# Small LoRA loads first, GpSimd's attention operands during the down products, retention's scores one chunk ahead of its outputs

## Chip, core and metric

The kernel runs on one core of a Trainium2 chip. The metric is the device time of one execution in microseconds (us), and the median of several executions is compared. The core's engines are TensorE (PE in the rows; its weight loads are PEld), VectorE (DVE), ScalarE (ACT), GpSimd (POOL) and SyncE (SP). Each runs its own instructions in order and waits on semaphores.

## What is computed

Four blocks follow one another on 1024 tokens of width 256, each with a residual and a layer norm: a retention block, a feed-forward block with 4-bit weights and a LoRA term, an attention block with 32 heads, and a mixture of 32 experts. The change touches the first two and what is made ready for the third.

```python
# retention, 8 heads, chunks of the sequence, q = x Wq + bq and so on
attn  = einsum(qi, ki) * D                   # decayed scores inside a chunk
out   = attn @ vi + (qi * cross_scale) @ S   # inner + cross
S     = chunk_decay * S + (ki * kv_scale).T @ vi
# feed forward
w_up   = ((w_up_q - 7.5) * scale).T
y1 = x1 @ w_up + b_up + x1 @ w_up_lora_a @ w_up_lora_b
x2 = relu(y1)
y2 = x2 @ w_down + b_down + x2 @ w_down_lora_a @ w_down_lora_b
```

## The kernel before

All of this is in `first_stages`, whose blocks of instructions are written by hand for each engine; what is written first on an engine runs first. fp32 operands of large products are split into a high and a low part (suffixes `_h`, `_l`), and a product is three matmuls (L55, L56, L57). ScalarE makes the high part and VectorE or GpSimd the low one.

**Opening.** SyncE issues all loads but four: `wqk`, `xT` and `bqk` (L363 to L365), then `wkv`, the constants, `x_tok`, and then the feed-forward weights (`ffn.load`) and the attention operands (`operands.load_first`). ScalarE issues the four small LoRA loads (`ffn.load_lora`: `lora_a` and `lora_b` of the up weight, then of the down weight). All four count on one semaphore, and TensorE's first instruction waits for all of them (L381). It then makes the LoRA products of four pieces of the up weight (L287), and after them the eight products of q and k (n = 0 to 7), which need `wqk_lo` and `xT_lo`. ScalarE waits for `wqk`, `xT` and `bqk` together (L503) and makes the high parts, VectorE the low ones.

**Retention loop.** The sequence has 8 chunks of 128 tokens (c = 0 to 7), with two buffers of `kv`, `aT`, `qgT`, `kg` and `state`. On TensorE a chunk is: [LoRA product of one piece of the down weight, L292, in chunks 3 to 6], state product (L438), cross product with the state (L446), outputs (L450, needs `aT` of this chunk), scores of chunk c + 1 (L420), and the k and v projection of chunk c + 2 (L55 to L57). On VectorE: decayed scores `aT` (L624), bias of k and v of chunk c + 1 (L617), masked state product (L629), state update (L635), one piece of the feed-forward weight out of 4 bits (L302), in chunks 3, 5 and 7 two scalings by the norm (L214), then the residual on the outputs (L647) and the norm's moments (L197, L199). GpSimd scales k and q (L560, L565), adds the LoRA product to a weight piece (`weights_full`, L571), makes low parts (`weights_low`, L575) and the reciprocal roots of the norm (`pool_rstd`). ScalarE copies LoRA products out of PSUM (`lora_copy`, L513) and makes the high parts (`weights_hi`, L517). Pieces 0 to 3 are the up weight, 4 to 7 the down weight. The last four high parts are made during the first up products, the last four low parts right after the loop. The up weight's parts lie in half 1 of `wset_h` and `wset_l`, the down weight's in `f_w1h` and `f_w1l`.

**Feed forward.** Two halves of 512 tokens (th = 0, 1): 8 up products each (TensorE; VectorE adds the bias and clips, L663; ScalarE makes `hid_h`, VectorE `hid_l`, L654), then 4 down products of 24 matmuls each, on whose results VectorE makes the norm. After low parts 4 to 7, GpSimd goes straight on with `operands.prepare_first`: six operations on the attention's cos and sin tables (L169), high and low part of the first k/v weights (L171, L173) and of the first query and output weights (L178, L180; half 0 of `wset_h` and `wset_l`). The four roots of the feed-forward norm stand behind all that. The attention block starts when the last transposed rows are split, behind a meeting of all engines.

## Time and profile before

| | us |
|---|---|
| median of 3 runs | 1148.94 |
| lowest and highest of them | 1148.51, 1151.74 |
| profiled execution, its own time | 1147.5 |
| span of its trace | 1145.7 |
| from the span's start to the first product of q and k | 15.90 |
| retention loop, first decayed scores to last moments | 33.12 to 84.14 |
| first TensorE instruction of the attention block | 147.75 |

TensorE is busy for 1042.1 us (91%) of the span, VectorE for 68%, ScalarE for 53%, GpSimd for 54%. The chain view follows the end of the program and says nothing on the first 150 us, so the first stages are read from the timeline of each engine: when an instruction starts, how long it takes, how long its engine was idle before it and what ended that. The "PEclk" column of the stretch view is the clock granted to TensorE as a share of 2.4 GHz: 1.00 is 2.4 GHz and 0.50 is 1.2 GHz.

### The profile page before, as it was taken

The numbers are of one execution on the slowest core, as the hardware profiler recorded it, in microseconds if no ns is written. First come the engines' busy times: TensorE is split into PE (matmuls) and PEld (weight loads), VectorE is DVE, ScalarE is ACT, GpSimd is POOL, SyncE is SP. The second block draws the span as 40 slices with busy tenths as digits, with TensorE's granted clock in tenths as the row PEclk, the third lists the DMA queues.
The fourth block names the chain that finished last, engine by engine and source line by source line (L and its number), as shares of the span: only waits on it lengthen the run. The fifth ranks groups of instructions, "written<-read, shape, count | busy, mean of one in ns | idle before, by whom it ended". The sixth has DMA issues, their size and how long they took to land. (4 is left out here: it accounts for less than half of the span.)

```text
span 1145.7 us, 22999 instructions
## 1 busy us (share of the span) xinstructions
PE 1042.1 (91%) x6376; PEld 908.3 (79%) x6376; DVE 778.5 (68%) x1808; ACT 610.5 (53%) x1777; POOL 614.0 (54%) x681
## 2 busy tenths in 40 slices
PE   6997958999999998999999999999999998679990
PEld 4876856888888887888888788888888886579980
DVE  1788747776777776776776676677777774455676
ACT  4112226666666665666666556666666664136541
POOL 0558236555566565556656564666565553155076
PEclk9899979999999999999999999999999999569995
DMA  9930010021011102110111201111110111189983
GB/s 281 323 120 1 1 55 19 20 66 29 20 20 56 29 19 69 29 20 20 56 29 20 68 20 29 20 57 20 29 20 23 25 20 28 55 308 401 404 279 92
DMA packets 55340, 91.73 MB, mean 80 GB/s; under 512 B 15104, under 2 KB 33536, under 8 KB 54048
## 3 DMA queue, kind: packets, MB, share of 16 engines
q1 hardware_dynamic: 41776, 72.24, 21.8%
q10 hardware_dynamic: 10352, 9.47, 2.4%
q0 software_dynamic: 3072, 8.39, 2.3%
q8 instruction: 58, 0.95, 0.3%
q14 instruction: 82, 0.67, 0.2%
HBM read 79.59 MB, written 18.74 MB: 86 GB/s over the span
## 5 line engine op out<-in xcount | busy, mean ns | idle before, releaser
L1064 ACT ACTIVATE a_probs<-ps,a_nbias 128x128 f32<-128x128 f32 (+7 forms) x256 | 192.8, 753 | 152.7 <-DVE a_nbias L1178 151.5
L1178 DVE CUSTOM_DVE_ANT_0 ps<-ps,a_mask,a_nqrs 128x128 f32<-128x128 f32 (+7 forms) x256 | 207.2, 822 | 61.4 <-issue 38.0
L1190 DVE TENSOR_TENSOR a_pT_l<-ps,a_pT_h 128x512 fp32r<-128x512 f32 x288 | 185.2, 685 | 90.9 <-ACT a_pT_h L1074 90.9
L936 POOL TENSOR_TENSOR a_qsum<-a_qrot 128x512 f32<-128x512 f32 x64 | 82.1, 1282 | 233.7 <-DVE a_qrot L828 233.7
L1074 ACT ACTIVATE a_pT_h<-ps 128x512 fp32r<-128x512 f32 x288 | 159.7, 619 | 11.4 <-PE ps L1335 10.5
L1335 PE MATMUL ps<-ident,a_probs 128*128 128x128 f32 x1152 | 155.1, 275 | 3.6 <-DVE a_pT_l L1190 2.7
L55 PE MATMUL ps<-a_kT_h,a_qT_h 128*128 128x512 f32 (+3 forms) x384 | 132.7, 346 | 14.3 <-issue 5.5
L1335 PEld LDWEIGHTS ps<-ident,a_probs 128*128 128x128 f32 x1152 | 130.6, 141 | 16.4 <-DVE a_pT_l L1190 6.4
L57 PE MATMUL ps<-a_kT_h,a_qT_l 128*128 128x512 f32 (+3 forms) x384 | 133.7, 348 | 0.0
L56 PE MATMUL ps<-a_kT_l,a_qT_h 128*128 128x512 f32 (+3 forms) x384 | 133.7, 348 | 0.0
L55 PE MATMUL ps<-a_pT_h,a_v_h 128*128 128x512 f32 x288 | 126.2, 438 | 0.0
L56 PE MATMUL ps<-a_pT_l,a_v_h 128*128 128x512 f32 x288 | 113.8, 395 | 0.0
L57 PE MATMUL ps<-a_pT_h,a_v_l 128*128 128x512 f32 x288 | 113.8, 395 | 0.0
L950 POOL TENSOR_TENSOR a_oT<-a_oT,a_recip 128x512 f32<-128x512 f32 x64 | 99.6, 1556 | 17.3 <-ACT a_oT L1111 11.7
L55 PEld LDWEIGHTS ps<-a_kT_h,a_qT_h 128*128 128x128 f32 x384 | 72.9, 190 | 34.8 <-issue 13.1
L961 POOL TENSOR_TENSOR a_oT_l<-a_oT,a_oT_h 128x512 fp32r<-128x512 f32 x64 | 85.1, 1330 | 9.6 <-POOL a_oT_h L957 8.2
L1111 ACT ACTIVATE a_oT<-ps 128x512 f32<-128x512 f32 x64 | 38.4, 600 | 87.9 <-PE ps L57 87.2
L56 PEld LDWEIGHTS ps<-a_kT_l,a_qT_h 128*128 128x128 f32 x384 | 72.8, 190 | 12.9
L55 PE MATMUL ps<-a_wset_h,a_oT_h 128*128 128x256 f32 x256 | 77.9, 304 | 5.5 <-POOL a_oT_l L961 4.9
L1042 ACT ACTIVATE a_square<-ps 128x128 f32<-128x128 f32 x256 | 67.0, 280 | 24.7 <-DVE a_qrot L828 23.8
L57 PEld LDWEIGHTS ps<-a_kT_h,a_qT_l 128*128 128x128 f32 x384 | 73.0, 190 | 8.4
L1158 DVE TENSOR_TENSOR a_qrot<-ps,a_cosw 128x512 f32<-128x512 f32 x64 | 44.1, 689 | 48.8 <-PE ps L57 36.8
(267 smaller groups left out, 2498.4 us busy)
## 6 DMA issues: line engine op xcount, KB each, us to landing
m_w<-in_m_w SPq DMA_DIRECT2D x63, 384.0 KB, 15.1
a_recip<-recip_rows SPq DMA_DIRECT2D x64, 256.0 KB, 4.0
a_wset<-in_a_wset SPq DMA_DIRECT2D x8, 1024.0 KB, 6.4
y_rows<-in_c_zero SPq DMA_DIRECT2D x1, 8064.0 KB, 33.0
y_rows<-m_yb ACTq DMA_DIRECT2D x63, 128.0 KB, 7.7
r_xT<-in_xT SPq DMA_DIRECT2D x1, 1024.0 KB
x_tok<-in_x SPq DMA_DIRECT2D x1, 1024.0 KB, 10.4
f_quant<-in_f_up_q SPq DMA_DIRECT2D x1, 1024.0 KB, 13.2
```

The source lines that it names most:

```text
L55: pe.matmul(out, w_h, x_h, start=start, stop=False)
L56: pe.matmul(out, w_h, x_l, start=False, stop=False)
L57: return pe.matmul(out, w_l, x_h, start=False, stop=stop)
L936: pool.tensor_tensor(qsum[:], qrot[:, 0, :], qrot[:, 1, :], ALU.add).then_inc(q_sum, 1)
L950: pool.tensor_tensor(oT[:].rearrange("p (h q) -> p h q", h=SET), oT[:].rearrange("p (h q) -> p h q", h=SET), recip[:].rearrange("p (q h) - ...
L961: pool.tensor_tensor(oT_l[:, s % 2, :], oT[:], oT_h[:, s % 2, :].bitcast(F32), ALU.subtract)\
L1042: act.activation(square[:, s % 2, h, :], ps[:, 4, h * HD:(h + 1) * HD], ACT.Square, accum_out=qss[:, s % 2, h:h + 1]).then_inc(q_sq, 1)
L1064: act.activation(probs[:, s % 2, h, 0:L], score_bank(s, h), ACT.Exp, scale=-1.0, bias=nbias[:, s % 2, h:h + 1], accum_out=total[:, s % 2, ...
L1074: act.activation(pT_h[:, u % FBUF, :], turn_bank(("p", s, kt)), ACT.Copy).then_inc(pT_hi, 1)
L1178: dve.tensor_tensor_reduce(out=score_bank(s, hh), in0=score_bank(s, hh), in1=mask[:, S - L:S], scale=nqrs[:, s % 2, hh:hh + 1], scalar=-MA ...
L1190: dve.tensor_tensor(pT_l[:, u % FBUF, :], turn_bank(("p", s, kt)), pT_h[:, u % FBUF, :].bitcast(F32), ALU.subtract).then_inc(pT_lo, 1)
L1335: end = pe.transpose(turn_bank(("p", s, kt))[:, h * P:(h + 1) * P], probs[:, s % 2, h, kt * P:(kt + 1) * P], ident)
```

## The change

1. The two LoRA loads of the up weight are issued first on SyncE's queue, with a semaphore of their own, and TensorE's first instruction waits for these two. `wqk` and `xT` are issued by ScalarE. The LoRA loads of the down weight follow `x_tok` on SyncE's queue.
2. TensorE's chunk becomes: [LoRA product, now in chunks 2 to 5], state product, cross product, scores of c + 1, projection of c + 2, outputs. VectorE makes k and v of chunk c + 2 at the end of chunk c, and the decayed scores of c + 1 before the outputs of c. The 4-bit step runs one piece earlier. State, scores and k/v have two buffers in both kernels.
3. All eight weight pieces are finished in the loop or right behind it. The up weight lies in half 0 of `wset_h` and `wset_l`, the down weight in half 1; `f_w1h` and `f_w1l` are gone.
4. GpSimd waits for the last up product of the first half (`up_mm` 8) before the tables, then makes two roots of the norm, waits for the last up product of the second half (`up_mm` 16), and makes the k/v and first weight parts there, with the other two roots between and behind them.

```diff
-            pe.wait_ge(ffn.lora_loaded, 16 * 4)
+            pe.wait_ge(ffn.lora_loaded[0], 16 * 2)
...
-            sp.dma_start(wqk[:], d["r_wqk"].rearrange("(k p) n -> p k n", p=P)).then_inc(qk_loaded, 16)
-            sp.dma_start(xT[:], d["xT"].rearrange("(k p) n -> p k n", p=P)).then_inc(qk_loaded, 16)
+            ffn.load_lora(sp, d, 0)
...
+            ffn.load_lora(sp, d, 1)
             ffn.load(sp, d)
...
-            ffn.load_lora(act, d)
+            act.dma_start(wqk[:], d["r_wqk"].rearrange("(k p) n -> p k n", p=P)).then_inc(qk_loaded, 16)
+            act.dma_start(xT[:], d["xT"].rearrange("(k p) n -> p k n", p=P)).then_inc(qk_loaded, 16)
...
-        w_h = [operands.wset_h[:, 1, :, :], sb("w1h", [P, FT, D], F32R)]
-        w_l = [operands.wset_l[:, 1, :, :], sb("w1l", [P, FT, D], F32R)]
+        w_h, w_l = ([pair[:, 0, :, :], pair[:, 1, :, :].rearrange("p a (f n) -> p (a f) n", n=D)]
+                    for pair in (operands.wset_h, operands.wset_l))
...
-        LATE = {3 + n - EARLY: n for n in range(EARLY, 8)}
+        LATE = {2 + n - EARLY: n for n in range(EARLY, 8)}
+        FULL = {c: (0, 1) if c == 1 else (c,) for c in range(1, NT)}
...
# GpSimd, in the loop and behind it
                 if c >= 1:
-                    weights_full(c - 1)
-                if 2 <= c < 6:
+                    for n in FULL[c]:
+                        weights_full(n)
+                if c >= 2:
                     weights_low(c - 2)
             rnorm.pool_rstd(pool, 3)
-            weights_full(7)
-            for n in range(4, 8):
-                weights_low(n)
-            operands.prepare_first(pool)
-            for p in range(4):
-                fnorm.pool_rstd(pool, p)
+            weights_low(6)
+            weights_low(7)
+            pool.wait_ge(up_mm, FT)
+            operands.prepare_tables(pool)
+            fnorm.pool_rstd(pool, 0)
+            fnorm.pool_rstd(pool, 1)
+            pool.wait_ge(up_mm, NHALF * FT)
+            operands.prepare_kv(pool)
+            operands.prepare_set(pool, 0)
+            operands.prepare_set(pool, 1)
+            fnorm.pool_rstd(pool, 2)
+            operands.prepare_set(pool, 2)
+            operands.prepare_set(pool, 3)
+            fnorm.pool_rstd(pool, 3)
```

TensorE in a retention chunk with a LoRA product, the kernel before. `f_lora_b`, `f_lora_a` are the LoRA factors, `r_kg` the scaled k, `r_qgT` the scaled q, `r_aT` the decayed scores.

```order
L292 MATMUL ps<-f_lora_b1,f_lora_a1 128x256 x2
L438 MATMUL ps<-r_kv,r_kg 128x128 x2
L446 MATMUL ps<-r_state,r_qgT 128x128 x2
L450 MATMUL ps<-r_kv,r_aT 128x32 x8
L420 MATMUL ps<-r_qkT 128x128 x8
L55 MATMUL ps<-r_wkv_h,xT_h 128x512
```

The same chunk on TensorE in the changed kernel:

```order
L296 MATMUL ps<-f_lora_b1,f_lora_a1 128x256 x2
L444 MATMUL ps<-r_kv,r_kg 128x128 x2
L452 MATMUL ps<-r_state,r_qgT 128x128 x2
L425 MATMUL ps<-r_qkT 128x128 x8
L55 MATMUL ps<-r_wkv_h,xT_h 128x512
...
L465 MATMUL ps<-r_kv,r_aT 128x32 x8
```

The outputs (`r_aT`) moved behind the next chunk's scores and the projection; nothing was added or taken away.

VectorE in a retention chunk, the kernel before:

```order
L624 TENSOR_TENSOR r_aT<-ps,r_decay 128x1024
L617 TENSOR_TENSOR r_kv<-ps,r_bkv 128x256 x2
L629 TENSOR_TENSOR r_fresh<-ps,r_blockdiag 128x256
L635 SCALAR_TENSOR_TENSOR r_state<-r_state,r_chunk_gain,r_fresh 128x128 x2
L302 SCALAR_TENSOR_TENSOR f_scale0<-f_quant0,f_scale0 128x512
L647 TENSOR_TENSOR x_tok<-ps,x_tok 128x256
```

The same on VectorE in the changed kernel:

```order
L650 TENSOR_TENSOR r_fresh<-ps,r_blockdiag 128x256
L656 SCALAR_TENSOR_TENSOR r_state<-r_state,r_chunk_gain,r_fresh 128x128 x2
L306 SCALAR_TENSOR_TENSOR f_scale0<-f_quant0,f_scale0 128x512
L640 TENSOR_TENSOR r_aT<-ps,r_decay 128x1024
L672 TENSOR_TENSOR x_tok<-ps,x_tok 128x256
L200 BN_STATS rn_stats<-x_tok 128x6
L202 BN_AGGR rn_mv<-rn_stats 128x2
L633 TENSOR_TENSOR r_kv<-ps,r_bkv 128x256 x2
```

The decayed scores are those of the next chunk now, and k and v those of the chunk after that.

GpSimd behind the retention loop, the kernel before (`a_cosw`, `a_sinw` are the attention's tables, `a_wkv` and `a_wset` its first weights, `fn_` the feed-forward norm):

```order
L571 TENSOR_TENSOR f_scale1<-f_lora_w,f_scale1 128x512
L575 TENSOR_TENSOR f_w1l<-f_scale1,f_w1h 128x512 x4
L169 TENSOR_TENSOR a_cosw<-a_cosw,a_normw 128x1024
...
L171 CAST a_wkv_h<-a_wkv 128x512
L173 TENSOR_TENSOR a_wkv_l<-a_wkv,a_wkv_h 128x512
...
L207 TENSOR_SCALAR fn_var<-fn_mv 128x2
```

The same on GpSimd in the changed kernel:

```order
L582 TENSOR_TENSOR a_wset_l<-f_scale1,a_wset_h 128x512 x2
L169 TENSOR_TENSOR a_cosw<-a_cosw,a_normw 128x1024
...
L210 TENSOR_SCALAR fn_var<-fn_mv 128x2
...
L173 CAST a_wkv_h<-a_wkv 128x512
L175 TENSOR_TENSOR a_wkv_l<-a_wkv,a_wkv_h 128x512
L181 CAST a_wset_h<-a_wset 128x512
L183 TENSOR_TENSOR a_wset_l<-a_wset,a_wset_h 128x512
```

Two low parts stand ahead of the tables in place of one addition and four low parts, and the first roots of the norm stand ahead of the k/v weights.

## Rows read from the trace of the kernel before

**Rows 1.** Stretches: length, PE, PEld, DVE, ACT, POOL busy us (instructions), clock, DMA, GB/s.
```profile
0.00:12.00 12.00, 3.22 (x4) 1.50 (x5) 1.83 (x2) 4.21 (x5) 0.79 (x7) 1.00 0.83 274
48.00:61.50 13.50, 13.50 (x56) 10.45 (x55) 7.72 (x16) 1.86 (x3) 6.75 (x7) 0.50 0.99 321
84.20:105.70 21.50, 14.61 (x73) 11.40 (x71) 19.12 (x21) 7.97 (x14) 17.39 (x12) 1.00 0.00 1
```

**Rows 2.** Timeline, opening: start us, us, engine, line, operation [idle before].
```profile
8.78 7.19 PE L287 MATMUL ps<-f_lora_b,f_lora_a 16*128 16x512 f32 x8 [8.78 <-DMA f_lora_b<-in_f_down_b]
9.08 1.06 ACT L504 ACTIVATE r_wqk_h<-r_wqk 128x1024 fp32r<-128x1024 f32 x1 [5.17 <-DMA r_bqk<-in_r_bqk]
...
11.31 2.35 DVE L604 TENSOR_TENSOR xT_l<-r_xT,xT_h 128x1024 fp32r<-128x1024 f32 x2
...
15.90 0.80 PE L55 MATMUL ps<-xT_h,r_wqk_h 128*128 128x512 f32 x1
```

**Rows 3.** DMA issues, 0 to 200 us: KB each, us from issue to landing.
```profile
f_lora_b<-in_f_up_b ACTq DMA_DIRECT2D x1, 64.0 KB, 4.3
```

**Rows 4.** Timeline of VectorE in the retention loop: decayed scores of chunks 0, 2, 3, 5; last moments.
```profile
33.12 1.22 DVE L624 TENSOR_TENSOR r_aT<-ps,r_decay 128x1024 f32<-128x1024 f32 x1 [1.39 <-PE ps L420]
...
43.91 1.19 DVE L624 TENSOR_TENSOR r_aT<-ps,r_decay 128x1024 f32<-128x1024 f32 x1
...
48.75 1.19 DVE L624 TENSOR_TENSOR r_aT<-ps,r_decay 128x1024 f32<-128x1024 f32 x1
...
66.61 1.19 DVE L624 TENSOR_TENSOR r_aT<-ps,r_decay 128x1024 f32<-128x1024 f32 x1
...
83.96 0.18 DVE L199 BATCH_NORM_AGGREGATE rn_mv<-rn_stats 128x2 f32<-128x6 f32 x1
```

**Rows 5.** Timeline of TensorE in the retention loop, chunks without LoRA product.
```profile
38.45 0.61 PE L438 MATMUL ps<-r_kv,r_kg 128*128 128x128 f32 x4
...
43.28 0.61 PE L438 MATMUL ps<-r_kv,r_kg 128*128 128x128 f32 x4
...
45.16 1.97 PE L450 MATMUL ps<-r_kv,r_aT 128*128 128x32 f32 x16 [0.82 <-DVE r_aT L624]
```

**Rows 6.** Timeline of TensorE in the retention loop, chunks with LoRA product.
```profile
67.73 1.13 PE L292 MATMUL ps<-f_lora_b,f_lora_a 16*128 16x256 f32 x4
...
73.82 1.12 PE L292 MATMUL ps<-f_lora_b,f_lora_a 16*128 16x256 f32 x4
```

**Rows 7.** Timeline of TensorE, up products and down products.
```profile
90.78 0.63 PE L224 MATMUL ps<-ident,x_tok 128*128 128x128 f32 x4 [2.67 <-DVE x_tok L214]
...
98.04 0.50 PE L55 MATMUL ps<-xT_h,a_wset_h 128*128 128x512 f32 x1 [1.01 <-DVE f_hid L663]
...
102.94 0.38 PE L55 MATMUL ps<-f_w1h,f_hid_h 128*128 128x256 f32 x1 [1.06 <-DVE f_hid_l L654]
```

**Rows 8.** Timeline of TensorE, later: first down product, last transposes of FFN.
```profile
105.70 0.39 PE L55 MATMUL ps<-f_w1h,f_hid_h 128*128 128x256 f32 x1 [2.14 <-DVE f_hid_l L654]
...
130.15 0.66 PE L224 MATMUL ps<-ident,x_tok 128*128 128x128 f32 x4 [1.99 <-DVE x_tok L214]
```

**Rows 9.** Timeline of VectorE beside GpSimd in the first up products.
```profile
88.01 2.63 DVE L214 TENSOR_SCALAR x_tok<-x_tok,rn_mv,rn_rstd 128x256 f32<-128x256 f32 x2
...
101.98 3.67 DVE L654 TENSOR_TENSOR f_hid_l<-f_hid,f_hid_h 128x512 fp32r<-128x512 f32 x2
```

**Rows 10.** Timeline of GpSimd: low parts, tables, k/v weights, roots of the norm.
```profile
87.42 3.07 POOL L575 TENSOR_TENSOR f_w1l<-f_scale,f_w1h 128x512 fp32r<-128x512 f32 x2 [0.91 <-ACT f_w1h L517]
...
96.12 2.83 POOL L169 TENSOR_TENSOR a_cosw<-a_cosw,a_normw 128x1024 f32<-128x1024 f32 x1
...
108.16 0.60 POOL L171 CAST a_wkv_h<-a_wkv 128x512 fp32r<-128x512 f32 x1
...
118.14 0.22 POOL L207 TENSOR_SCALAR fn_var<-fn_mv 128x2 f32<-128x2 f32 x1
...
143.56 0.22 POOL L207 TENSOR_SCALAR fn_var<-fn_mv 128x2 f32<-128x2 f32 x1 [4.67 <-DVE fn_mv L199]
```

69 lines of the change are left out of this document (41 added, 28 removed).

## The prediction

> **What bounds the kernel now.** The change lies in the first 148 us of a span of 1145.7 us; the attention and expert blocks keep their instructions. I read the stretch view first, to find where TensorE is busy and at which clock, then each engine's timeline for what ended its idle time. Three places stand out. In the opening, TensorE's first instruction waits until 8.78 for the last of four LoRA loads, works on LoRA products for 7.19 us, and starts the q/k products at 15.90, though the low part of the first half of `xT`, half of the 2.35 us that begin at 11.31, is there at 12.5 [rows 2]. In the retention loop, 33.12 to 84.14 (51.0 us), a chunk takes 4.84 us on VectorE when nothing disturbs it (43.91 to 48.75), and two chunks from 48.75 to 66.61 take 17.86 [rows 4]; the granted clock is 0.50 (1.2 GHz) from 48.0 to 61.5, with TensorE busy all the time [rows 1]. It fell after a chunk in which TensorE had stood for 0.82 us at the outputs, for the decayed scores [rows 5]. From 84.2 to 105.7 TensorE works for 14.61 us of 21.5 and VectorE for 19.12 [rows 1]: the waits are 2.67, 1.01, 1.06 and 2.14 us, each for VectorE [rows 7, 8].
>
> **The opening.** The pair of up LoRA loads, issued at 1.21, landed 4.3 us later [rows 3], at 5.5; it is the last down load that TensorE waits for until 8.78 [rows 2]. With the first pair alone, TensorE ends its LoRA products at 5.5 + 7.2 = 12.7. The other condition is `xT`: its chain from the landing to the first low part took 12.5 - 9.08 = 3.4 us [rows 2]. Were the landing unchanged, the q/k products would begin at 12.7, which is 3.2 us earlier. But `wqk` and `xT` no longer stand ahead of everything on one queue: they are on ScalarE's, while SyncE's brings 1.4 MB of `wkv`, `bkv` and constants at once. The trace has no two full queues side by side at this place. The lower bound is a landing as before; the upper one is an even share until twice 1.57 MB are through, near 11.6 us since 12 us x 274 GB/s = 3.29 MB had moved by 12.0 [rows 1], thus q/k at 15.0, 0.9 earlier. I take a landing at 10.1, nearer to the unchanged one since the first things on SyncE's queue are small, and q/k at 13.5: **-2.4 us** (-3.2 to -0.9). If the clock rises as long after the first q/k product as now, all that follows moves by as much. The down LoRA loads stand behind 1 MB of `x_tok` now and are needed some 25 us later, in chunk 2; they cost two issues ahead of the 4-bit weights, whose first user ran without a wait.
>
> The Trainium skill ("DMA: Bandwidth & Descriptors", Queues, rings and completion order) says that each DMA engine takes turns between queues, a whole packet at a time. By that rule splitting the loads over two issuers delays `xT` by what SyncE's packets hold. The first rival works this out from rows; that four LoRA loads of 160 KB together took until 8.78 beside SyncE's bulk [rows 2] agrees with taking turns.
>
> **The retention loop.** No instruction is added or dropped. Before, outputs of c wait for the scores of c to be decayed, and the scores of c + 1 come behind the outputs, so each engine stands where the other is late. After, each has what it needs from a chunk earlier. So a chunk takes the longer of two sums. TensorE: 43.28 - 38.45 = 4.83 us without a LoRA product [rows 5] and 73.82 - 67.73 = 6.09 with one [rows 6]. VectorE: 4.84 [rows 4], plus 0.65 in three chunks for scalings, plus about 0.5 where GpSimd holds it up, 5.3 to 6.0. I walk through it from the point 33.1. Chunk 0 still has its parts in a row, decayed scores 1.2, scores 0.7, projection 1.4, outputs 1.9, and ends at 38.3. Chunk 1: 4.9. Chunk 2: 6.2. Chunks 3 to 5: 6.1 each, TensorE bound. Chunk 6 with eight transposes: 5.8. Chunk 7, no scores and no projection: 3.5. Residual and moments of it: 1.2. That ends at 38.3 + 4.9 + 6.2 + 18.3 + 5.8 + 3.5 + 1.2 = 78.2, against 84.14: **-5.9 us**. All of it hangs on the clock: the two chunks at 1.2 GHz cost 17.86 - 2 x 6.09 = 5.7 us now, and the walk has none. Bounds: 0 (the clock falls again, and the order gives nothing else) to -8. The wait for LoRA copies is new in its place: TensorE's projection waits for ScalarE's copy, which stands behind `weights_hi`, which waits for GpSimd's `weights_full`, which stands behind `gains`. In the walk the copy is ready 0.7 us before TensorE asks in chunk 3, 1.5 and more in the others; so it costs nothing, and this is the rival on the slower side.
>
> **First up and down products.** Now VectorE's operations on SBUF alone stretch when GpSimd is at work: two scalings 2.63 us, from 88.01 until GpSimd's pair of low parts, 3.07 us from 87.42, is over [rows 10]; two low parts of the hidden rows 3.67 from 101.98 [rows 9]. Before, GpSimd makes four low parts and then the tables (from 96.12) beside the up products. After, two low parts are left (2.6 us, right behind the last moments) and the tables start with `up_mm` 8. The wait of 2.67 before the last rnorm transposes becomes about 1.5, that of 1.01 goes, and those of 1.06 and 2.14 shrink, but do not vanish: the tables' first piece of 2.8 us starts just when the last two low parts of the hidden rows are due. What is late next is exactly these: I count 1.6 us of the 3.2 as left. Sum: 1.2 + 1.0 + 1.6 = 3.8, of which I take **-3.2 us** (-5 to -1), since VectorE's own work on each up product is next to bind.
>
> **Second half.** The tables take 12.0 us (96.12 to 108.16) [rows 10], and the second up products need a norm root only 5 products after their start, so the roots behind the tables are in time. The k/v and weight parts, 10.0 us (108.16 to 118.14) [rows 10], move to `up_mm` 16, at about 127.6 on the old clock. There VectorE still has three low parts, three scalings and the sum with the bias to do, of which TensorE waits for the last scaling (1.99 us now) [rows 8]. Each can be held up by a GpSimd piece; those are five high parts of 0.60 and five low parts of (10.0 - 3.0) / 5 = 1.4. Lower bound 0, upper bound two low parts, 2.8: **+1.8 us**, nearer to two than to none, since two lie on the way but each may be half over when VectorE comes. The end: GpSimd is through with all of it at 127.6 + 10.0 + a root of 1, about 138.6, or 143 with its wait for the third root; the last root is due at 143.56 [rows 10]. So nothing is added there, and the cover is 0.5 to 5 us; were it gone, the attention block would start later by just what is lacking.
>
> **Sum.** -2.4 - 5.9 - 3.2 + 1.8 = -9.7 us. Against the profiled execution's own 1147.5 that gives 1137.8. That execution was 1.4 us below the median of the three runs, 1148.94, so I expect a median of **1139.2 us**. 0.3% of it, 3.4 us, is about what a measurement of this kernel can tell from no change.
>
> **Rivals.** (a) `xT` is starved: ScalarE's queue gets no more than SyncE's, and SyncE's later, larger loads join in. With the landing at 11.6 the opening gives 0.9 instead of 2.4: 1140.7. With a landing at 14 it loses 1.5: 1143. For it: four tiny loads took until 8.78 beside one full queue [rows 2]. Against: what stands first on SyncE's queue is small.
> (b) The clock falls once more inside the loop. For it: the kinds of product are the same, the LoRA products come a chunk earlier, and idle time of 0.4 to 0.5 us is left in chunks 0 and 1, where VectorE is the longer. Against: from 67.73 on the same products ran with LoRA products and hardly a wait, 6.09 us a chunk [rows 6], which they only can at the full clock. It would cost the 5.7 us again: 1145.
> (c) Slower than before: GpSimd's chain paces the loop. Per chunk it has two gains (together as wide as one low part, 1.4 us), an addition and a low part (2.8) and in three chunks a root (about 1), 4.2 to 5.2 us as estimates from the 1.4 above, and each piece can wait for VectorE. From k and v of a chunk over gains, root, addition, ScalarE's high part and copy, projection and outputs back to k and v two chunks on I count 10.4 us, against 12.2 that TensorE needs for two chunks. It decides from 1.8 us more delay in two chunks. At 3 us lost in each of five chunks, 15 in all, the time is 1139.2 + 15 = 1154.2. Against: beside a VectorE at work a pair of low parts took 3.07 us [rows 10], 0.3 more than two times 1.4.
> (d) The change moves waits without shortening anything, because VectorE is the bound in the loop with or without the order, and the second half gives back what the first gains: 1147.
>
> **Chances.** Forecast, 1133 to 1142: 0.54. (a) in its strong form, 1142 to 1144: 0.10. (b) 1143 to 1147: 0.20. (c) above 1152: 0.06, with smaller delays than reckoned counted to (d). (d) 1145.5 to 1151: 0.10. The range from 1133 to 1146 leaves out (c), most of (d) and the end of (b), under 0.2. Faster by more than 0.3% (below 1145.5): forecast, (a) and most of (b), 0.81. Within 0.3%: 0.13. Slower: 0.06.
>
> **What would show it.** The q/k products begin near 13.5; ScalarE's first high part starts near 10 and no later than 11.6. The loop lasts 45 to 46 us, its LoRA chunks 6.1, with TensorE almost never waiting for the decayed scores, and the clock at 1.00 in it. The wait before the rnorm transposes is under 2 us; the first down product's waits are together under 2. The wait before the fnorm transposes in the second half is 3 to 4.5 us in place of 1.99. The attention block begins at 138 us in place of 147.75. I am wrong if the clock is at 0.50 in the loop for over 5 us, if ScalarE's copies hold the projections, or if the attention and expert blocks, which I take as unchanged, differ by more than 2 us.

## The result, and the profile after

| | before | after |
|---|---|---|
| median, first comparison | 1148.94 (5 runs, 1148.14 to 1151.74) | 1140.69 (5 runs, 1139.11 to 1143.37) |
| median, second comparison, another chip | 1147.11 (29 runs) | 1144.97 (12 runs) |
| profiled execution, first comparison | 1147.5, span 1145.7 | 1141.33, span 1139.5 |

The ratio is 0.9924 (95% interval 0.9903 to 0.9944) in the first comparison and 0.9977 (0.9959 to 0.9996) in the second, so the change makes the kernel faster in both: by 0.76% in one and 0.23% in the other, and the two intervals together leave 0.04% to 0.97%. They do not overlap; what lies between them is taken up below.

The profiles put the change's own effect between the first product and the start of the attention block. Stretches of the changed kernel (columns as in [rows 1]):

```profile
0.00:12.00 12.00, 6.40 (x8) 2.49 (x8) 2.80 (x3) 5.17 (x7) 0.80 (x7) 1.00 0.78 283
...
21.00:135.00 114.00, 104.99 (x695) 90.21 (x694) 86.71 (x152) 24.01 (x39) 57.55 (x58) 0.91 0.44 128
...
42.20:45.60 3.40, 3.40 (x27) 2.76 (x26) 3.33 (x9) 0.66 (x2) 2.38 (x4) 0.55 1.36 572
...
49.00:52.40 3.40, 3.40 (x27) 2.81 (x25) 2.84 (x7) 0.60 (x1) 2.35 (x3) 0.56 1.08 379
...
62.60:66.00 3.40, 3.40 (x24) 2.74 (x26) 2.77 (x8) 0.60 (x1) 2.78 (x4) 0.57 0.94 304
...
79.60:83.00 3.40, 3.40 (x16) 3.30 (x16) 1.03 (x3) 0.52 (x1) 0.22 (x1) 0.50 0.02 5
...
84.20:105.70 21.50, 18.58 (x98) 15.20 (x98) 17.61 (x24) 5.54 (x9) 10.28 (x6) 0.94 0.00 0
```

and of the kernel before, the one stretch that was not shown:

```profile
21.00:135.00 114.00, 102.81 (x670) 86.62 (x669) 83.06 (x147) 25.18 (x41) 59.53 (x59) 0.93 0.46 128
```

Up to 12.0 the queues moved 283 GB/s instead of 274, and TensorE was busy for 6.40 us instead of 3.22 [rows 1]. From 84.2 to 105.7 it was busy for 18.58 us instead of 14.61. But over 21 to 135 the mean granted clock is 0.91 instead of 0.93: the clock, 0.50 for 13.5 us in a row before, now goes down to 1.2 GHz for 3.4 us each near 42, 49 and 63 and for some 10 us from 77 on. That is about 20 us at 1.2 GHz in this stretch; before it was 17, the other 3.4 us near 106.

ScalarE and TensorE in the changed kernel, timeline, opening:

```profile
8.11 1.06 ACT L511 ACTIVATE r_wqk_h<-r_wqk 128x1024 fp32r<-128x1024 f32 x1 [5.08 <-DMA r_bqk<-in_r_bqk]
```
```profile
5.60 7.19 PE L291 MATMUL ps<-f_lora_b,f_lora_a 16*128 16x512 f32 x8 [5.60 <-DMA f_lora_b<-in_f_up_b]
12.72 0.80 PE L55 MATMUL ps<-xT_h,r_wqk_h 128*128 128x512 f32 x1
...
18.43 0.51 PE L56 MATMUL ps<-xT_l,r_wqk_h 128*128 128x512 f32 x1
```

At the last of these lines the q/k products go over from 0.63 us each to 0.40. In the kernel before, the line is this one:

```profile
20.33 0.56 PE L56 MATMUL ps<-xT_l,r_wqk_h 128*128 128x512 f32 x1
```

TensorE in the loop and behind it: outputs of chunks 0 to 7 (L465), the cross product of chunk 7 (L452), then what waits in the feed-forward block:

```profile
33.78 1.87 PE L465 MATMUL ps<-r_kv,r_aT 128*128 128x32 f32 x16
...
39.02 1.87 PE L465 MATMUL ps<-r_kv,r_aT 128*128 128x32 f32 x16
...
46.64 1.87 PE L465 MATMUL ps<-r_kv,r_aT 128*128 128x32 f32 x16
...
54.23 1.87 PE L465 MATMUL ps<-r_kv,r_aT 128*128 128x32 f32 x16
...
60.33 1.87 PE L465 MATMUL ps<-r_kv,r_aT 128*128 128x32 f32 x16
...
67.94 1.87 PE L465 MATMUL ps<-r_kv,r_aT 128*128 128x32 f32 x16
...
72.77 1.87 PE L465 MATMUL ps<-r_kv,r_aT 128*128 128x32 f32 x16
77.09 1.19 PE L452 MATMUL ps<-r_state,r_qgT 128*128 128x128 f32 x4 [2.45 <-DVE x_tok L672]
78.08 3.46 PE L465 MATMUL ps<-r_kv,r_aT 128*128 128x32 f32 x16
...
89.53 0.63 PE L227 MATMUL ps<-ident,x_tok 128*128 128x128 f32 x4 [0.78 <-DVE x_tok L217]
...
100.58 0.39 PE L55 MATMUL ps<-a_wset_h,f_hid_h 128*128 128x256 f32 x1 [1.08 <-DVE f_hid_l L681]
...
102.26 0.39 PE L55 MATMUL ps<-a_wset_h,f_hid_h 128*128 128x256 f32 x1 [1.05 <-DVE f_hid_l L681]
...
126.06 0.66 PE L227 MATMUL ps<-ident,x_tok 128*128 128x128 f32 x4 [3.07 <-DVE x_tok L217]
```

VectorE at the same places:

```profile
30.36 1.22 DVE L640 TENSOR_TENSOR r_aT<-ps,r_decay 128x1024 f32<-128x1024 f32 x1
...
31.95 0.61 DVE L656 SCALAR_TENSOR_TENSOR r_state<-r_state,r_chunk_gain,r_fresh 128x128 f32<-128x128 f32 x2
...
43.75 1.08 DVE L656 SCALAR_TENSOR_TENSOR r_state<-r_state,r_chunk_gain,r_fresh 128x128 f32<-128x128 f32 x2
...
72.12 2.76 DVE L656 SCALAR_TENSOR_TENSOR r_state<-r_state,r_chunk_gain,r_fresh 128x128 f32<-128x128 f32 x2
74.80 0.68 DVE L306 SCALAR_TENSOR_TENSOR f_scale<-f_quant,f_scale 128x512 f32<-128x512 int32 x1
75.40 1.21 DVE L640 TENSOR_TENSOR r_aT<-ps,r_decay 128x1024 f32<-128x1024 f32 x1
76.54 0.41 DVE L672 TENSOR_TENSOR x_tok<-ps,x_tok 128x256 f32<-128x256 f32 x1
...
82.50 0.18 DVE L202 BATCH_NORM_AGGREGATE rn_mv<-rn_stats 128x2 f32<-128x6 f32 x1
...
98.50 3.70 DVE L681 TENSOR_TENSOR f_hid_l<-f_hid,f_hid_h 128x512 fp32r<-128x512 f32 x2
```

and GpSimd:

```profile
72.18 1.26 POOL L578 TENSOR_TENSOR f_scale<-f_lora_w,f_scale 128x512 f32<-128x512 f32 x1
73.41 1.32 POOL L582 TENSOR_TENSOR a_wset_l<-f_scale,a_wset_h 128x512 fp32r<-128x512 f32 x1
...
97.48 2.50 POOL L169 TENSOR_TENSOR a_cosw<-a_cosw,a_normw 128x1024 f32<-128x1024 f32 x1 [11.22 <-PE ps L57]
99.94 3.40 POOL L169 TENSOR_TENSOR a_sinw<-a_sinw,a_normw 128x512 f32<-128x512 f32 x2
...
122.62 0.86 POOL L173 CAST a_wkv_h<-a_wkv 128x512 fp32r<-128x512 f32 x1 [9.10 <-PE ps L57]
...
139.15 0.22 POOL L210 TENSOR_SCALAR fn_var<-fn_mv 128x2 f32<-128x2 f32 x1 [0.32 <-DVE fn_mv L202]
...
143.30 0.10 POOL L921 MEMSET a_power<- 128x8 f32 x1 [3.14 <-POOLq L312]
```

The last of these lines is GpSimd's first instruction of the attention block; before, it stood at 147.71. Between fixed points of the two profiles:

| stretch | before | after | difference |
|---|---|---|---|
| start to first q/k product | 15.90 | 12.72 | -3.18 |
| to the first decayed scores | 17.22 | 17.64 | +0.42 |
| retention loop, to the last moments' end | 51.02 | 52.32 | +1.30 |
| to the first down product | 15.40 | 14.55 | -0.85 |
| to the first fnorm transposes of the second half | 28.03 | 25.16 | -2.87 |
| to the attention block | 20.14 | 20.91 | +0.77 |
| all up to there | 147.71 | 143.30 | -4.41 |
| the rest of the span | 998.0 | 996.2 | -1.8 |

The opening and the first up and down products are shorter, the second half is a little longer, and the loop, from which more than half of the gain was to come, is longer too.

### The profile page after: what moved, and what is told of

Its sections match the earlier page's. It is cut to its first block and busy times, and to the rows that moved or that the text cites. A ratio compares the mean times of both kernels' runs of the same rounds, so it can differ in the third digit from the quotient of the medians.

```text
span 1139.5 us, 23013 instructions
## 1 busy us (share of the span) xinstructions
PE 1042.0 (91%) x6376; PEld 909.0 (80%) x6376; DVE 780.2 (68%) x1808; ACT 610.5 (54%) x1777; POOL 612.9 (54%) x681
## 6 DMA issues: line engine op xcount, KB each, us to landing
x_tok<-in_x SPq DMA_DIRECT2D x1, 1024.0 KB, 10.1
```

## The experiments

Each row's two medians are from one chip: the rows e1_open to e4_open_pool share one, a_again to e7_gates another, the last four a third. Rows of different chips are compared with care, since the changed kernel itself has 0.9924 on one and 0.9977 on another. The ratio is estimated together with its interval and is not the quotient of the two medians: it lies up to 0.0013 from that, and for e11_new_best, where the quotient is 0.9937, 0.0020. "Loop" (first scores on TensorE to the end of the last moments), "clock" (mean granted, 21 to 135 us, from the stretch view) and "attention" (GpSimd's first instruction of that block) are from the one profiled execution. "All runs" is the clock over the whole span, mean of all runs of the kernel, less that of the runs of before beside it, in thousandths; the standard error of such a difference is 0.8 to 1.9.

| kernel | median (runs) | before (runs) | ratio, 95% | loop | clock | attention | all runs |
|---|---|---|---|---|---|---|---|
| before | | | | 51.9 | 0.93 | 147.7 | |
| after | 1140.69 (5) | 1148.94 (5) | 0.9924, 0.9903-0.9944 | 53.1 | 0.91 | 143.3 | |
| e1_open | 1144.59 (12) | 1145.55 (24) | 0.9979, 0.9960-0.9998 | 52.5 | 0.87 | 148.1 | -2.2 |
| e2_pool | 1141.23 (7) | 1145.55 (24) | 0.9959, 0.9938-0.9979 | 49.1 | 0.96 | 141.7 | +0.7 |
| e3_ret | 1147.37 (12) | 1145.55 (24) | 1.0027, 1.0003-1.0050 | 51.2 | 0.91 | 149.3 | -2.3 |
| e4_open_pool | 1138.39 (6) | 1145.55 (24) | 0.9933, 0.9911-0.9954 | 51.1 | 0.94 | 139.1 | +0.6 |
| a_again | 1144.97 (12) | 1147.11 (29) | 0.9977, 0.9959-0.9996 | 54.3 | 0.88 | 146.7 | -1.8 |
| e5_spread | 1144.21 (12) | 1147.11 (29) | 0.9979, 0.9959-0.9999 | 50.0 | 0.96 | 140.4 | -2.1 |
| e6_fill | 1144.84 (12) | 1147.11 (29) | 0.9981, 0.9964-0.9998 | 53.3 | 0.93 | 145.2 | +2.1 |
| e7_gates | 1138.12 (6) | 1147.11 (29) | 0.9931, 0.9905-0.9956 | 52.1 | 0.94 | 136.4 | +1.1 |
| e8_tail | 1142.82 (12) | 1147.63 (25) | 0.9968, 0.9946-0.9991 | 49.8 | 0.90 | 143.0 | -2.5 |
| e9_old_spread | 1138.27 (8) | 1147.63 (25) | 0.9922, 0.9893-0.9951 | 50.2 | 0.97 | 135.9 | +0.1 |
| e10_low_late | 1143.60 (12) | 1147.63 (25) | 0.9968, 0.9941-0.9996 | 52.3 | 0.93 | 143.1 | -0.4 |
| e11_new_best | 1140.45 (6) | 1147.63 (25) | 0.9917, 0.9885-0.9949 | 53.6 | 0.90 | 142.4 | -1.2 |

**The opening alone** (e1_open), against the kernel before:

```diff
-            pe.wait_ge(ffn.lora_loaded, 16 * 4)
+            pe.wait_ge(ffn.lora_loaded[0], 16 * 2)
...
-            ffn.load_lora(act, d)
+            act.dma_start(wqk[:], d["r_wqk"].rearrange("(k p) n -> p k n", p=P)).then_inc(qk_loaded, 16)
+            act.dma_start(xT[:], d["xT"].rearrange("(k p) n -> p k n", p=P)).then_inc(qk_loaded, 16)
```

> The kernel before with only the opening changed: up LoRA loads first on SyncE's queue with their own semaphore, wqk and xT issued by ScalarE. Theory T (each part moves the start of what follows, and the attention block keeps what it is given): in the changed kernel the q/k products began 3.2 us earlier, so this alone gives 2.5 to 3.5 us, 1145.4 to 1146.4. Rival R (the clock decides: whatever moves the retention loop against the moments at which the clock changes gains or loses more than the shift): anything from 0 to -8 us. The trace would show the q/k products at 12.7 in both.

The q/k products began at 12.61, 3.29 us earlier, and the first scores at 28.78 instead of 32.26. By the ratio it is worth 2.4 us (0.21%, interval 0.2 to 4.6 us). In the profile the lead was gone at the attention block (148.1 instead of 147.7): the clock was at 0.50 for 13.6 us around 60, for 6.9 us at 102 and for 3.4 us each at 34, 88 and 130. TensorE waits at 88 as it did before:

```profile
87.89 0.63 PE L224 MATMUL ps<-ident,x_tok 128*128 128x128 f32 x4 [2.67 <-DVE x_tok L214]
```

**Weights and GpSimd's part alone** (e2_pool), with the LoRA products of the down weight in chunks 2 to 5:

```diff
-        LATE = {3 + n - EARLY: n for n in range(EARLY, 8)}
+        LATE = {2 + n - EARLY: n for n in range(EARLY, 8)}
+        FULL = {c: (0, 1) if c == 1 else (c,) for c in range(1, NT)}
...
-            operands.prepare_first(pool)
+            pool.wait_ge(up_mm, FT)
+            operands.prepare_tables(pool)
```

> The kernel before with only the weights' and GpSimd's part changed: all eight weight pieces finished in the loop, tables after the first up products, k/v and first weights after the second up products. Theory T: the wait before the last rnorm transposes falls from 2.67 to about 0.8 and that of 1.01 goes, the two at the low parts of the hidden rows stay near 1.1 each; the wait before the fnorm transposes rises from 1.99 to 3.1. Together -2 to -3 us, 1146 to 1147. Rival R: the earlier weight work in the retention loop lengthens VectorE's chunks and takes it back: 1148 to 1150.

```profile
86.39 0.63 PE L227 MATMUL ps<-ident,x_tok 128*128 128x128 f32 x4 [1.42 <-DVE x_tok L217]
```

Faster by 0.41% (0.2% to 0.6%), 4.7 us: the largest part of the change. The waits behind the loop fell from 2.67, 1.01, 1.06 and 2.14 to 1.42, 0, 1.09 and 1.06. The loop itself was 2.8 us shorter; only two short stretches in it ran at 1.2 GHz, of 3.4 us each, where before one of 13.5 us did. That part is of this one profile: over its 7 runs the mean clock is 0.7 thousandths above before's, within the error.

**The retention order alone** (e3_ret):

```diff
-                pe.wait_ge(aT_done, c + 1)
-                for h in range(RH):
-                    last = pe.matmul(ps[:, 6, h * RD:(h + 1) * RD], aT[:, c % 2, h % 4, h // 4, :],
...
                     rnorm.tensor(pe, 1)
+                pe.wait_ge(aT_done, c + 1)
+                for h in range(RH):
+                    last = pe.matmul(ps[:, 6, h * RD:(h + 1) * RD], aT[:, c % 2, h % 4, h // 4, :],
```

> The kernel before with only the order in the retention loop changed (scores and projection ahead of the outputs on TensorE; decayed scores and k/v early on VectorE), weights as before. Theory T, as predicted: chunks of 4.9 and 6.1 us and the clock held, -5.9 us, 1143. Rival R, from the changed kernel's trace, where the loop from the first scores to the last moments took 53.1 us against 51.9 and the clock fell three times: nothing is gained by the order itself, -1 to +2 us, 1148 to 1151.

Slower by 0.27% (0.03% to 0.50%), 3.1 us. The loop took 51.2 us, 0.7 less than before. The attention block came 1.6 us later, but 0.84 of that stood at the first scores already (33.10 against 32.26), before the new order begins. The mean clock of the runs is 2.3 thousandths under before's; at the 0.6 to 1.4 us that a thousandth goes with (a_again, below) that is 1.4 to 3.3 us, so most of the loss can be the clock. The clock fell in four places of the loop instead of one, and TensorE now waits for the rows that VectorE adds. The state update of chunk 6 on VectorE and that wait:

```profile
75.52 1.73 DVE L640 SCALAR_TENSOR_TENSOR r_state<-r_state,r_chunk_gain,r_fresh 128x128 f32<-128x128 f32 x2
```
```profile
79.46 0.68 PE L446 MATMUL ps<-r_state,r_qgT 128*128 128x128 f32 x4 [0.69 <-DVE x_tok L654]
```

**The change without its retention order** (e4_open_pool): the changed kernel with the loop's order on TensorE and VectorE as before, that is, the last diff undone.

> The changed kernel with the retention order of before (opening and GpSimd's part changed). Theory T: it lacks the 5.9 us of the order, so it stands near 1145 to 1146. Rival R (the order gives nothing): as fast as the changed kernel, 1140 to 1142.

0.9933. The product of e1_open and e2_pool is 0.9979 x 0.9959 = 0.9938: within the intervals the two parts add up to all that was measured. The whole change has 0.9924 in one comparison and 0.9977 in the other, and alone the new order is slower, so it is no part of the gain. How much of the gain it takes back inside the whole change is not measured: this kernel and the changed one were not run on the same chip.

**The changed kernel again** (a_again), the same code, beside the next three:

> The changed kernel once more, beside the next three. If the order in the retention loop gives nothing in company either, it stands level with or above the 1138.4 us (0.9933 of before) that the same kernel had with the old order. If the order pays once the weight work lies in the loop, it stands 2 us or more below it. I expect 0.993 to 0.996 of before.

The same waits stood in the same places, with the same lengths:

```profile
78.72 0.68 PE L452 MATMUL ps<-r_state,r_qgT 128*128 128x128 f32 x4 [2.44 <-DVE x_tok L672]
```

but the attention block began 3.35 us later than in the first profile. The mean clock from 21 to 135 was 0.88 instead of 0.91. Worked out from these, 114 us x 0.03 = 3.4 us of work at the full clock: enough for the whole difference between the two profiles of one kernel. The times of single runs follow the clock too: in each of the ten sets of 12 or more runs of one kernel, a run was shorter by 0.6 to 1.4 us for each 0.001 that its mean granted clock was higher. The runs of a_again had a mean clock of 0.945 and those of the changed kernel in the first comparison 0.948. At that rate this is 2 to 5 us, which covers the 4.3 us between their two medians. The gap between the two ratios is larger, since the kernel before was 1.8 us faster in the second comparison; that part, and why one set of runs is granted more, stays open.

**The projection in halves** (e5_spread), one wide group of products ahead of the scores and one in the middle of the outputs, against the changed kernel:

```diff
+                if c + 2 < NT:
+                    project(c + 2, (0,))
                 if c + 1 < NT:
                     scores(c + 1)
-                if c + 2 < NT:
-                    project(c + 2)
...
                 for h in range(RH):
+                    if h == RH // 2 and c + 2 < NT:
+                        project(c + 2, (1,))
```

> The changed kernel, with the projection of chunk c + 2 in two halves of three full-width products: one ahead of the scores of c + 1, one in the middle of the outputs of c. Nothing is added or left out. Theory C (the granted clock falls in the loop because narrow products, on 32 rows or 32 columns, follow one another for about 4.6 us, and that eats the gain of the order): the clock stays at 1.00 through more of the loop, the mean granted clock of the runs rises by 0.001 to 0.003, and the time falls by 1 to 4 us against the changed kernel. Rival D (the waits between engines, not the clock, set the loop): time and clock as in the changed kernel, within 1 us.

In the profile the clock stayed at 1.00 until about 73, and the loop was 3 to 4 us shorter than in the two profiles of the changed kernel. That did not last: the median is 0.8 us under a_again's, well inside the intervals, the mean clock of all 12 runs is the same (0.9447 and 0.9449), and e8_tail and e10_low_late, which have the same split, fell to 1.2 GHz at 47 and 61 and at 55 and 62 in their profiles. This one profile had been lucky; splitting the projection does not hold the clock. The wait of 2.45 us ahead of the cross product of chunk 7 was unchanged.

**Wide products put in** (e6_fill): four more products of 256 columns in each chunk, whose results nobody reads.

```diff
                     pe.wait_ge(out_done, c)
+                for _ in range(4):
+                    pe.matmul(ps[:, 6, D:2 * D], wqk_h[:, 0, 0:P], xT_h[:, 0, S - D:S], start=True, stop=True)
```

> The changed kernel with four extra full-width products of 256 columns in each chunk, ahead of the cross product; their result is not used. At 2.4 GHz they cost 4 x 0.12 = 0.48 us a chunk, 3.8 us in all. Theory C: the clock stays up in the loop and wins back more than they cost, so the loop is no longer than the 53.1 us it took (from the first scores to the last moments), and the time is equal or below the changed kernel's. Rival D: 3 to 4 us slower, the clock as before or down as well.

The clock stayed at 1.00 until 74, and here the runs bear it out: over 12 runs the mean clock is 0.9488, against 0.9449 in a_again. The loop was no shorter than after's (53.3 against 53.1), and the median is the same as a_again's: the added products, 3.8 us by the estimate above, cost about what the clock gave. TensorE was busy through the slow stretches of the changed kernel as well (3.40 of 3.40 us from 42.2, at 0.55), so idle time does not mark those stretches. What the added products changed, the mix of TensorE's work or the timing of the engines, this run does not separate.

**Finer starting points for GpSimd** (e7_gates), against e4_open_pool:

```diff
-            pool.wait_ge(up_mm, FT)
+            pool.wait_ge(hid_lo, FT)
             operands.prepare_tables(pool)
             fnorm.pool_rstd(pool, 0)
             fnorm.pool_rstd(pool, 1)
-            pool.wait_ge(up_mm, NHALF * FT)
             operands.prepare_kv(pool)
+            pool.wait_ge(up_mm, NHALF * FT)
+            pool.wait_ge(fnorm.s_x, 4)
```

> Opening and GpSimd's part of the change with the old retention order, and three finer gates for GpSimd: the tables wait for the last low part of the hidden rows in place of the last up product; the k/v weights come right behind the second root of the norm; the first query and output weights wait also for the fourth scaling of the norm. Theory L (VectorE is held by GpSimd's pieces at exactly the two places where TensorE waits for it): the waits of 1.09 and 1.06 us at the first down products nearly go, the one before the second transposes falls from 3.06 to 1.99, so -2 to -3 us against 1138.4, 0.991 of before. Rival M (the waits are VectorE's own work, the later start of the tables moves the trouble on to the roots of the norm): no gain, or 1 to 2 us lost at the start of the second half's scalings.

```profile
95.90 0.38 PE L55 MATMUL ps<-a_wset_h,f_hid_h 128*128 128x256 f32 x1 [0.17 <-DVE f_hid_l L674]
...
119.19 0.66 PE L227 MATMUL ps<-ident,x_tok 128*128 128x128 f32 x4 [1.99 <-DVE x_tok L217]
```

The two waits for low parts of the hidden rows (1.08 and 1.05) became one of 0.17, and 3.07 became 1.99. So those waits were GpSimd's doing: its tables and weight parts stood beside VectorE's last low parts. In time that shows nothing against e4_open_pool, 0.9931 and 0.9933, but the two were run on different chips, and 3 us would not show between them. Beside a_again on the same chip it is 6.9 us faster; these two kernels differ in the order of the loop and in the starting points, and the run does not say how much is whose.

**Chunk 6's rows first** (e8_tail), against e5_spread:

```diff
-                if c + 1 < NT:
+                if c + 2 < NT:
                     ffn.dequantise(dve, c + 1)
                     decayed(c + 1)
...
                 dve.tensor_tensor(x_tok[:, c, :], ps[:, 6, 0:D], x_tok[:, c, :], ALU.add).then_inc(out_done, 1)
+                if c + 2 == NT:
+                    decayed(c + 1)
+                    ffn.dequantise(dve, c + 1)
```

> Beside the kernel with the projection split in halves, VectorE now adds chunk 6's outputs to the rows ahead of the last decayed scores and the last 4-bit piece. Theory: the 2.45 us that TensorE waited for that addition ahead of the cross product of chunk 7 falls to about 0.5 to 1, first down product 1 to 2 us earlier than 94.2, median 1 to 3 us under the split kernel's, ratio to before near 0.996. Rival (the wait only covers for work that is late anyway, and the last outputs now wait for their decayed scores): the wait moves behind the cross product, first down product at 94.2 +- 0.7, ratio 0.998.

```profile
72.94 0.68 PE L453 MATMUL ps<-r_state,r_qgT 128*128 128x128 f32 x4 [0.71 <-DVE x_tok L675]
...
73.98 3.23 PE L468 MATMUL ps<-r_kv,r_aT 128*128 128x32 f32 x16 [0.36 <-DVE r_aT L643]
...
77.73 0.66 PE L227 MATMUL ps<-ident,x_tok 128*128 128x128 f32 x2 [0.51 <-DVE x_tok L217]
```

The wait of 2.45 became 0.71 and 0.36, and 0.51 at the transposes. The cause of the wait is shown: VectorE came late to the addition. The first down product began at 92.66 instead of 94.20. Part of that lead is the opening's: the loop, at 49.8, gained only 0.2 us on e5_spread's 50.0, less than the 1.2 us by which the loops of after and a_again, one kernel, differ. The clock was low again at the end of the loop (0.65 from 72 to 80) and in two places that e5_spread's profile has not (47 and 61). The ratio, 0.9968, is that of the theory, but its interval holds the rival's 0.998 too.

**The old order with the projection split** (e9_old_spread), against e7_gates:

```diff
                 for h in range(RH):
+                    if h == RH // 2 and c + 2 < NT:
+                        project(c + 2, (0,))
...
                 if c + 2 < NT:
-                    project(c + 2)
+                    project(c + 2, (1,))
```

> The old order of retention (outputs ahead of the next scores) with the opening, the GpSimd part and its finer starting points, and with the projection split: its first half in the middle of the outputs. Theory (what pays in the loop is a clock that is held, by wide products between the narrow ones): stretches at 1.2 GHz in the loop fall from 13.6 us to under 7, scores to last moments 47 to 50 us instead of 52.1, ratio to before near 0.990. Rival (VectorE is the bound and waits for the outputs, which end 0.7 us later now): no gain, 52 us, ratio 0.993.

```profile
21.00:135.00 114.00, 103.90 (x727) 88.53 (x725) 88.91 (x165) 25.33 (x41) 61.40 (x63) 0.97 0.46 129
```

One stretch of 6.8 us at 1.2 GHz was left in the loop and the mean clock of this profile is the highest of all (0.97), though over its 8 runs it is that of before. The loop took 50.2 us, and the attention block started 11.8 us earlier than in before's profile. That is at the edge of the theory's 47 to 50 us, but the time, 0.9922, lies nearer to the rival's 0.993 than to the theory's 0.990, and its interval also holds e7_gates' 0.9931: that a held clock pays is not shown by the time. The rest of the span took 999.8 us here, 1.8 more than before, as in e5_spread: part of the lead is not there at the end.

**The down weight's low parts a chunk later** (e10_low_late), against e5_spread:

```diff
-                if c >= 2:
-                    weights_low(c - 2)
+                if c >= 3:
+                    weights_low(c - 3)
             rnorm.pool_rstd(pool, 3)
+            weights_low(5)
```

> Beside the split kernel, GpSimd makes each low part of the down weights one chunk later, so that only one operation as wide as a low part stands beside VectorE's state update of chunk 6. Theory (GpSimd's pieces stretch the state update): the update of chunk 6 takes about 1.5 us instead of 2.76, the wait of the cross product of chunk 7 falls from 2.45 to about 1.2, ratio near 0.997. Rival (the pieces merely move): the update or the scalings behind it are held as long, the wait stays within 0.3 of 2.45, ratio 0.998 or, with the later pieces beside the up products, 1.000.

```profile
70.95 2.76 DVE L660 SCALAR_TENSOR_TENSOR r_state<-r_state,r_chunk_gain,r_fresh 128x128 f32<-128x128 f32 x2
```
```profile
71.01 1.26 POOL L581 TENSOR_TENSOR f_scale<-f_lora_w,f_scale 128x512 f32<-128x512 f32 x1
72.25 1.31 POOL L585 TENSOR_TENSOR a_wset_l<-f_scale,a_wset_h 128x512 fp32r<-128x512 f32 x1
```

The edit did not take a piece away from chunk 6: low part 3 took the place of low part 4, and the state update stood beside two GpSimd operations again, with the same 2.76 us and the same wait of 2.45. So the run tells nothing against the theory and does not test it. e3_ret does: there, one wide GpSimd operation stands beside the same update, which takes 1.73 us (more below).

**Everything that helped, in the new order** (e11_new_best): e8_tail with e7_gates' starting points (the diff shown there).

> The new order of retention with everything that helped: projection in halves, chunk 6's addition ahead of the last decayed scores, and GpSimd's finer starting points. Theory (the new order is as good as the old one once its tail and clock are mended): within 0.2% of the old order with the same starting points, ratio 0.992 to 0.994, last moments 78 to 80. Rival (the new order costs time by itself, more waits on VectorE in chunk order): ratio 0.996 or above, 3 us over the old order's.

0.9917 (0.9885 to 0.9949), beside 0.9922 for the old order on the same chip: within 0.1% by the ratios, though by the medians it is 2.2 us (0.2%) slower. It is faster than e8_tail by 2.4 us, about the 3.1 us of waits that the starting points take away. But the last moments ended at 83.0, not 78 to 80, with the clock at 0.50 for 13.7 us around 60, and the profile's span is 3.8 us over e9_old_spread's. Whether the two orders differ once mended is not settled by 6 and 8 runs.

## Why the prediction held, and where it was wrong

The predicted median was 1139.2 with a range of 1133 to 1146; the first comparison gave 1140.69, the second 1144.97. Both lie in the range. The sum behind it, -9.7 us, was 3.5 too large by the profiled execution it was made against: 1147.5 became 1141.33, or -6.2. The first comparison's median lies closer to the forecast than its working deserves: the loop missed by 7.2 us, and the other terms happened to give back half of it (0.8 in the opening, 0.5 in the first products, 1.0 in the second half and 1.8 in the rest of the span, less 0.4 ahead of the first scores). That is luck, as nothing ties these terms to the loop. The second median, 1144.97, is outside the forecast's 1133 to 1142 and inside rival (b)'s 1143 to 1147. "Faster by over 0.3%" is what the first comparison shows (0.76%); the second shows 0.23%.

**The opening, -2.4: -3.18.** The mechanism held and the size was at the lower bound. The step "I take a landing at 10.1" failed: ScalarE's first high part began at 8.11, 0.97 earlier than in [rows 2], not later. That is no chance: in the eleven profiles with the new opening it began at 8.03 to 8.49, in the three with the old one at 9.08 to 9.35. TensorE then ran from the first LoRA product to the last without a gap, and `xT`'s low part was through (10.34 + 2.35 for both halves) before it was wanted. Rival (a), a starved `xT`, did not occur, though SyncE's queue had 1.7 MB of `wkv`, `bkv` and constants to bring and not the 1.4 that the prediction counts; no term rests on that number. The turn-taking between queues that the Trainium skill tells of ("DMA: Bandwidth & Descriptors", Queues, rings and completion order) cost `xT` nothing that this trace shows; the first 12 us moved 283 GB/s. One condition of this term failed, "if the clock rises as long after the first q/k product as now": the products stayed at 0.63 us each for 5.7 us behind the first one (12.72 to 18.43) instead of 4.4 (15.90 to 20.33), which fits the 0.42 us that were lost up to the decayed scores.

**The loop, -5.9: +1.30.** This is the step that failed. It rested on "each has what it needs from a chunk earlier", so that a chunk takes the longer of two sums, at the full clock. Of the 5.9 us, 5.7 were by the prediction's own price the two chunks at 1.2 GHz, so the order was to shorten the chunks by 0.2 us and to keep the clock up. It did not keep it up: about 16 us of the loop ran at 1.2 GHz, against 13.5 before, where the prediction had called itself wrong above 5. With half of these times taken off, an estimate of both loops at the full clock, they are 45 us long each: the order shortened nothing. By the walk's own terms (from output products to output products):

| | walk | measured |
|---|---|---|
| chunk 0, from its decayed scores to its outputs' end | 5.2 | 5.29 |
| chunk 1 | 4.9 | 5.24 |
| chunk 2 | 6.2 | 7.62 |
| chunk 3 | 6.1 | 7.59 |
| chunk 4 | 6.1 | 6.10 |
| chunk 5 | 6.1 | 7.61 |
| chunk 6 | 5.8 | 4.83 |
| chunk 7 with the last moments | 4.7 | 8.04 |

Two things make up most of the 7.2 us. In chunks 2, 3 and 5 TensorE is busy all the time, and the extra 1.4 to 1.5 us each are what a stretch of 3.4 us at about 0.55 costs (3.4 x 0.45 = 1.5): 4.4 us. Chunk 4, with the same products at 1.00, took the 6.10 of the walk. This is rival (b), in several short falls instead of one long one. The column of all runs speaks for the new order and against chance: of seven kernels with that order, the six without added products were granted less than before beside them (0.4 to 2.5 thousandths), and of four with the old order and GpSimd's new part none was. It does not prove it, since single differences are within one to three standard errors, and the opening alone, with the old order, was granted 2.2 less, too, which stays unexplained. With added wide products (e6_fill) the new order was granted 2.1 more. The chance of 0.20 given to it was too low: the argument against it, that two chunks had run at 6.09, showed that the products can run at the full clock, not that they will.

Chunks 6 and 7 are 2.4 us over together (5.8 was 4.83, and 4.7 was 8.04), and chunks 0 and 1 are 0.4. What went wrong lies behind chunk 6. "Each has what it needs" left out one pair: TensorE's cross product of chunk c + 1 writes where VectorE must first have taken the outputs of c, and VectorE now reaches that addition only behind the state update, the 4-bit step and the decayed scores. Up to the outputs of chunk 5 the time all but fits (0.23 us of waiting at 70.57); in chunk 6, with no LoRA product or projection on TensorE, it does not. Outputs 6 ended at 74.64, the addition began at 76.54, and TensorE stood for 2.45 us; behind that came some 10 us at 1.2 GHz, in which the last outputs took 3.46 instead of 1.87. e8_tail, which moves the addition forward, has waits of 0.71 and 0.36 there. The clock fell at that place all the same, so the slow stretch is not shown to come from the wait.

What made VectorE late is first of all the state update of chunk 6: 2.76 us, where the two operations of chunk 0, with no GpSimd operation beside them, are through in 0.61. It began at 72.12; GpSimd's addition ran 72.18 to 73.44 and its low part 73.41 to 74.73, and the update ended at 74.88. The decayed scores at 75.40, beside another GpSimd operation (75.56), took 1.21 as always; they read one of their operands from PSUM. The seven updates of the changed kernel go by what GpSimd does beside them: 0.61 with nothing, 1.08 to 1.10 beside the scaling of q (128x256, three times), 1.63 beside an addition of 128x512 (twice), and 2.76 beside two operations of 128x512. The Trainium skill ("SBUF — State Buffer", SBUF: two separate sides) says that a VectorE operation with two inputs in SBUF and a GpSimd operation that reads SBUF exclude each other for a whole instruction, whichever is first. These rows agree with it. e10_low_late, which was to show it by an edit, did not, but e3_ret does: it has the same order on TensorE and VectorE, and GpSimd makes no low part in its chunk 6, only the addition (1.26 us from 75.58). There the update took 1.73 and the wait was 0.69. Of the 1.76 us between the two waits, 1.03 are the update's. The other 0.7 are TensorE's: in e3_ret, chunk 6 still has a LoRA product, and its outputs end that much later behind the update's start. In all seven profiles of this order with both operations in chunk 6 the update took 2.75 or 2.76.

**First up and down products, -3.2: about -3.7.** The waits of 2.67, 1.01, 1.06 and 2.14 [rows 7, 8] are 0.78, 0, 1.08 and 1.05, together 3.97 less, against 3.8 counted. "What is late next is exactly these: I count 1.6 us of the 3.2 as left" was somewhat low; 2.13 are left, with VectorE's pair of low parts at 98.50 taking 3.70 beside the tables, 3.67 in [rows 9]. The first wait, counted at about 1.5, is 0.78, so the two errors cancel. The clock moved through these stages unforeseen: the down products ran at 1.00, where before there was a stretch at 0.70 behind the wait of 2.14, but the first up products began at 0.50, left over from the end of the loop. That the shorter waits kept the clock up is not shown: a_again, with the same waits, has a slow stretch of 3.4 us at 103.

**Second half, +1.8: +0.77.** The wait ahead of the transposes is 3.07 instead of 1.99 [rows 8], inside the forecast of 3 to 4.5. One low part was held (1.17 instead of 0.68), not two. At the end GpSimd was in time: it waited 0.32 us for the input of the last root (139.15).

**The rest, 0: -1.8** in the profile, inside the 2 us allowed. Over all profiles it went from 995.7 (e4_open_pool) to 999.8 (e5_spread, e9_old_spread), with the same code; nothing here explains which it will be.

**Rivals (c) and (d).** ScalarE's copies held no projection: the timeline shows no such wait, so (c) did not come. (d) is half true: in the loop, the order of work moved the waits (0.82 and 0.3 at the outputs became 2.45 at the cross product) and shortened nothing, and alone it went with a time longer by 0.27%.

## What to carry to other kernels

When a loop is re-ordered so that one engine runs ahead, list every buffer that the other must empty first and walk the last iterations with it: there the cover of the regular ones is missing, and one late operation is enough. A walk at the full clock is a lower bound; price the clock with a chance of its own, since TensorE may be busy throughout a stretch and still be slowed (3.40 of 3.40 us, at 0.55), and compare profiles by their mean granted clock before reading a difference as the change's. Test a change part by part: here the two plain parts gave all of the gain that can be measured, and the clever one, alone, gave none.

## What was not expected of the hardware

- A busy TensorE lost its clock (3.40 us busy out of 3.40 at 0.55, 42.2 to 45.6), and four more wide products a chunk raised the mean clock of the whole program from 0.9449 to 0.9488 over 12 runs each, at no gain in time.
- ScalarE waits for `wqk`, `xT` and `bqk`. With the first two on a queue of their own, beside a full one, it could start 0.97 us earlier than with all three at the head of one queue (8.11 against 9.08), though `wqk` and `xT` were issued at the same times within 0.01 us in both, 0.74 and 1.24.
- Two profiles of the same code differed by 3.35 us at the attention block with the same waits; the clock of that stretch was 0.91 in one and 0.88 in the other.
